# The last layer's first matrix product: the weights' rests times the rounded tokens alone, on the two halves of the array

## The chip, the cores and the metric

The kernel runs on one core of a Trainium2 chip. The metric is the device time of one execution in microseconds. Before the change three runs took 830.72, 834.18 and 835.03 us, the median is 834.18. The profile comes from one more execution, which took 832.38 us; its span, from the first instruction to the last, is 830.2 us.

## The reference, cut to what matters

An image model of two layers on 128 images: a wavelet tokenizer, a long convolution with a mixture of experts (layer 0), and sigmoid attention with a second mixture of experts (layer 1). Between the parts `h` has the shape 128 images x 96 tokens x 64 channels. The change is in the last part, the second mixture:

```python
def _L1_ffn_ref(x, W1, b1, Wg, bg, Wd, bd):       # C = 64, HID = 256, E = 8
    xf = x.reshape(-1, orig_shape[-1])            # 12288 tokens x 64
    H = jax.nn.gelu(xf @ W1 + b1, approximate=False)
    probs = jax.nn.softmax((H @ Wg + bg) / TEMP, axis=-1)
    assign = jnp.argmax(probs, axis=-1)
    out = jnp.zeros_like(xf)
    for e in range(Wd.shape[0]):
        y = H @ Wd[e] + bd[e]
        out = out + jnp.where((assign == e)[:, None], probs[:, e:e + 1] * y, 0.0)
    return out
...
h = h + _L1_attn_ref(_layernorm(h), ...)
h = h + _L1_ffn_ref(_layernorm(h), ...)
```

The product in question is `xf @ W1`: 64 channels to 256 hidden values, in two chunks of 128.

## The kernel before, in words

The kernel has five phases, one after the other: `tokens`, `route`, `experts`, `attention`, `last_layer`. Each has one instruction stream per engine, written out by hand, with semaphores between them. The last three work on groups of 4 images, 384 tokens (`GT`); there are 32 groups (`NG`).

The kernel splits fp32 numbers into a rounded part ("high") and the rest of it ("low"), both of the type `F32R`, and multiplies the parts. The tokens lie in `xs`, 128 partitions x 12288 columns: rows 0 to 63 hold the 64 channels rounded, rows 64 to 127 hold the rests of the same channels. The weights `up2_high` hold W1 rounded, in rows 0 to 63 and once more in rows 64 to 127, and `up2_low` hold W1's rests in both halves in the same way. So one matmul of `up2_high` over all 128 rows of `xs` gives rounded weights times rounded tokens plus rounded weights times rests, and one of `up2_low` gives the weights' rests times the rounded tokens plus the weights' rests times the tokens' rests.

In `last_layer`, `run_bodies` calls a body per group index g and writes some bodies out at both ends; those between run in a loop of two bodies per round. `RUN = (-1, NG + 1, 5, NG - 2)` means: first index -1, last 33, and 5 to 30 in the loop. Within a body, `within(edge, s)` says whether the work that lags s groups behind takes part.

TensorE's body has this order: `up(g)` computes the hidden values of group g+1 (L1653 and L1655, for chunk 0 and then for chunk 1, into the PSUM tiles `la_up0` and `la_up1`); then for the three tiles of 128 tokens of group g come the `down` matmuls (L1674, into `la_y`), a third of a tile at a time, 12 per tile; between them stand `turn_marks` (L1687, a transposition of the marks of the chosen expert into a free corner of `la_up`) and `bias_and_pick` (L1693). `up` first waits for ACT: for the gelu that empties its bank (`activated`) and for the copy of the marks out of it (`marks_copied`).

ACT does the gelu (L1734) and the rounding (L1758) of each chunk, the marks (L1742) and their copy out of PSUM (L1750). DVE does the rests of the hidden values (L1791), the choice of the expert (L1801 to L1807) and the pick (L1815). POOL multiplies by the probability and adds the residual (L1637, L1641), and then raises `finished`. SP issues the DMAs: per body the load of the residual of group g (L1609) and the store of the output of group g-2 (L1612), each behind a wait for `finished`. DMAs of SP go out in the order in which they are written.

In `attention` there are matmuls of 64 rows in pairs, one on rows 0 to 63 and one on rows 64 to 127 (`at_xm`, L1320, and `at_scores`, L1333), and ahead of and behind them `at_ax` matmuls of 96 or 128 rows (L1342, L1370). L344 and L350 are in `tokens`, where 128-row matmuls are followed by some of 64 rows. L1025 to L1048 are in `experts`: `ex_up` and `ex_down` with 128 and with 64 columns of weights. No DMA of the kernel before runs within SBUF in the last layer; the phase `route` has some of 96 KB into `xs`.

Of the kernel before, what the change touches and what calls it, by code (L numbers as in the profile page):

```python
# [6 lines left out]
F32 = mybir.dt.float32  # L7
F32R = mybir.dt.float32r
# [9 lines left out]
D = 64  # L18
# [4 lines left out]
GT = GB * T  # L23
NG = B // GB
# [5 lines left out]
HC = HID // 128  # L30
# [866 lines left out]
def nth_of_parity(g, q):  # L897

    return Half(g + (2 - q))


def within(edge, shift, low=0):

    return edge is None or low <= edge - shift < NG


def at_least(edge, shift, low):
    return edge is None or edge - shift >= low
# [14 lines left out]
def experts(nc, sb, pb, sem, A, P):  # L923
# [4 lines left out]
    with ExitStack() as tmp:  # L928
# [37 lines left out]
        late_gates = ps_misc[:, 256:256 + 2 * T]  # L966
        RUN = (-2, NG + 3, 6, NG - 3)
        WARM_UP = 6
        AHEAD = (NG - 2, NG - 1)

        with nc.Block() as block:
            @block.sync
            def _(sp):
# [9 lines left out]
                def body(g, r, edge):  # L983
# [24 lines left out]
                    if edge == 5:  # L1008
                        for k in range(1, LAST + 1):
                            sp.wait_ge(P["gates_stored"][k], 64)  # L1010
                        with nc.allow_non_contiguous_dma(reason="a few small transposed weights"):
                            for dst, raw in late_loads(A, P):
                                sp.dma_start(dst, raw).then_inc(P["late_loaded"], 16)
                run_rings(sp, body, *RUN)
                for i in range(2):
# [128 lines left out]
            def _(dve):  # L1144
# [8 lines left out]
                def body(g, r, edge):  # L1153
# [32 lines left out]
                    if edge == 2:  # L1186
                        choice_weigh(nc, dve, C, LAST)
                run_rings(dve, body, *RUN)

# [358 lines left out]
def last_layer(nc, sb, pb, sem, A, P):  # L1548
# [4 lines left out]
    with ExitStack() as tmp:  # L1553
        def scratch(name, shape, dt=F32):
            return tmp.enter_context(nc.sbuf_tensor(name, shape, dt))

        hidden = scratch("hidden2", [128, HC * GT])
        hh = [scratch(f"hidden_high{i}", [128, HC * GT], F32R) for i in range(2)]
        hl = [scratch(f"hidden_low{i}", [128, HC * GT], F32R) for i in range(2)]
# [10 lines left out]
        hs = [scratch(f"residual{i}", [128, NT * D]) for i in range(2)]  # L1570
        ps_up = [pb(f"la_up{i}", [128, 512]) for i in range(HC)]
        ps_y = [pb(f"la_y{i}", [128, 1024]) for i in range(NT)]
        upped = sem("la_upped")
        activated = sem("la_activated")
        high = sem("la_high")
# [21 lines left out]
        turned_at = lambda t: ps_up[t % 2][:, GT:GT + 128]  # L1597
        CHOICE = 3
        SHARE = 5
        RUN = (-1, NG + 1, 5, NG - 2)  # L1600

        with nc.Block() as block:
            @block.sync
            def _(sp):
                def body(g, q, edge):
                    if within(edge, 0):
                        if at_least(edge, 0, 2):
                            sp.wait_ge(finished, g - 1)
                        sp.dma_start(tiles(hs[q]), h_tiles[:, bass.ds(g * NT, NT), :]).then_inc(loaded[q], 16)  # L1609
                    if within(edge, 2):  # L1610
                        sp.wait_ge(finished, g - 1)
                        sp.dma_start(out_tiles[:, bass.ds((g - 2) * NT, NT), :], tiles(y[q])).then_inc(stored[q], 16)  # L1612
                run_bodies(sp, body, *RUN)
                for s in stored:
                    sp.wait_ge(s, 16 * (NG // 2))
# [27 lines left out]

            @block.tensor
            def _(pe):
                def up(g, edge):
                    for c in range(HC):
                        if at_least(edge, -1, 1):
                            pe.wait_ge(activated, g * HC + (c + 1))
                        if c == 0 and at_least(edge, 0, 1):  # L1650
                            pe.wait_ge(marks_copied, g * NT - 1)
                        x = P["xs"][:, bass.ds((g + 1) * GT, GT)]
                        nc.tensor.matmul(ps_up[c][:, 0:GT], P["up2_high"][:, c * 128:(c + 1) * 128], x,  # L1653
                                         start=True, stop=False)
                        nc.tensor.matmul(ps_up[c][:, 0:GT], P["up2_low"][:, c * 128:(c + 1) * 128], x,  # L1655
                                         start=False, stop=True).then_inc(upped, 1)

                def down(g, q, t, edge, third):
                    if t == 0:
# [37 lines left out]
                def body(g, q, edge):  # L1697
                    main, mid = within(edge, 0), within(edge, 1)
                    before = None if edge is None else edge - 1
                    up_to = (g + 2) * HC if within(edge, -1) else NG * HC  # L1700
                    first_up = up_to - 1 if within(edge, -1) else up_to
                    if within(edge, -1):
                        up(g, edge)
                    if main:
                        down(g, q, 0, edge, 0)
                    if mid:
                        bias_and_pick(g - 1, 1)
                    if main:
                        down(g, q, 0, edge, 1)
                    if mid:  # L1710
                        turn_marks(g - 1, 2, before, first_up)
                    if main:
                        down(g, q, 0, edge, 2)
                        down(g, q, 1, edge, 0)
                    if mid:
                        bias_and_pick(g - 1, 2)
                    if main:
                        down(g, q, 1, edge, 1)
                        turn_marks(g, 0, edge, up_to)
                        down(g, q, 1, edge, 2)  # L1720
                        down(g, q, 2, edge, 0)
                        bias_and_pick(g, 0)
                        down(g, q, 2, edge, 1)
                        turn_marks(g, 1, edge, up_to)
                        down(g, q, 2, edge, 2)
# [273 lines left out]
```

## Time and profile before

| | |
|---|---|
| time, median of 3 runs | 834.18 us |
| the profiled execution's own time | 832.38 us |
| its span | 830.2 us |
| PE (matmuls), share of the span | 90% |
| DVE | 75% |
| ACT | 60% |
| POOL | 34% |
| granted clock of TensorE, mean | 0.933 |
| last layer, first to last instruction | about 615.5 to 830.2 us |

The shares are means over the five phases. PE and PEld are TensorE's matmuls and its loads of weights; a matmul's duration is modelled and longer than the distance to the next one, since they are pipelined: the distance between two starts is what one of them costs. `128*64` in a row is the number of rows and columns of the array that a matmul uses. A granted clock of 1.00 is 2.4 GHz, one of 0.50 is 1.2 GHz.

### The profile page before, as it was taken

The page shows a single profiled execution, that of the slowest core. Times are in us where ns is not written, and L with a number is a line of the kernel's source. Part 1 is how long each engine was busy: PE and PEld are TensorE (multiplying, and loading weights), DVE is VectorE, ACT ScalarE, POOL GpSimd, SP SyncE. Part 2 cuts the span into 40 slices and gives each one's busy share as a digit, 9 for nine tenths or more (in the row PEclk, how much of TensorE's full clock was granted, in tenths as well). Part 3 has the DMA queues.
Part 4 walks back from the last instruction along what each step waited for, and adds up shares of the span by engine and source line. Part 5 has one row for each costly group of instructions (what it writes and reads, how often), then busy time and mean ns, then how long its engine had stood idle before and what let it go on. Part 6 is the DMA issues. An engine that isn't in the chain of part 4 may idle for free. (4 is left out here: it accounts for less than half of the span.)

```text
span 830.2 us, 20509 instructions
## 1 busy us (share of the span) xinstructions
PE 751.3 (90%) x5954; PEld 602.2 (73%) x5954; DVE 619.2 (75%) x1518; ACT 495.0 (60%) x1160; POOL 279.7 (34%) x411
## 2 busy tenths in 40 slices
PE   6989655689999993899999999999969999999996
PEld 3668555577888882566666666666649999999996
DVE  1786888287888883478777877878747888888886
ACT  4872444266667671667777777777655555555553
POOL 3442664202222224444424242434121223222322
PEclk9999755599999997799999999999969999999999
DMA  9920244413222222112121111111100111111111
GB/s 180 197 45 2 48 101 100 89 24 68 60 59 56 52 55 66 53 40 58 40 57 38 52 43 49 46 47 38 24 20 17 34 28 28 32 34 28 28 37 31
DMA packets 105124, 43.70 MB, mean 53 GB/s; under 512 B 92375, under 2 KB 104235, under 8 KB 105084
## 3 DMA queue, kind: packets, MB, share of 16 engines
q1 hardware_dynamic: 104484, 43.11, 23.5%
q8 instruction: 21, 0.34, 0.2%
q14 instruction: 19, 0.16, 0.1%
q10 hardware_dynamic: 312, 0.08, 0.1%
q0 software_dynamic: 288, 0.02, 0.0%
HBM read 23.51 MB, written 13.37 MB: 44 GB/s over the span
## 5 line engine op out<-in xcount | busy, mean ns | idle before, releaser
L1411 ACT ACTIVATE attn<-at_scores 96x768 f32<-96x768 f32 x128 | 99.7, 803 | 29.4 <-PE at_scores L1333 27.1
L1453 DVE TENSOR_TENSOR xm_low<-at_xm,xm_high 128x384 fp32r<-128x384 f32 x128 | 65.4, 553 | 65.1 <-ACT xm_high L1404 65.1
L105 POOL TENSOR_TENSOR ln_variance<-ln_power,norm_consts 96x4 f32<-96x4 f32 x64 | 12.6, 198 | 275.5 <-DVE ln_power L99 275.5
L1342 PE MATMUL at_ax<-attn,x_tokens 96*64 96x384 f32 x512 | 95.5, 493 | 0.3 <-ACT attn_sum L1435 0.3
L1150 DVE TENSOR_TENSOR gated<-hidden,ex_gate 128x384 f32<-128x384 f32 x128 | 68.5, 550 | 22.7 <-PE ex_gate L1035 19.7
L1674 PE MATMUL la_y<-down_low,hidden_high 128*128 128x256 f32 (+1 forms) x384 | 82.8, 297 | 0.0
L1674 PE MATMUL la_y<-down_high,hidden_high 128*128 128x256 f32 (+1 forms) x384 | 78.2, 285 | 0.5 <-DVE chosen_output L1815 0.5
L1674 PE MATMUL la_y<-down_high,hidden_low 128*128 128x256 f32 (+1 forms) x384 | 77.8, 284 | 0.0
L1113 ACT ACTIVATE hidden<-ex_up,up_bias 128x384 f32<-128x384 f32 x128 | 69.2, 580 | 10.0 <-PE ex_up L1027 7.1
L1458 DVE COPY attn_x<-at_ax 128x384 f32<-128x384 f32 x128 | 67.8, 551 | 5.1 <-PE at_ax L1342 2.7
L1815 DVE TENSOR_REDUCE chosen_output<-la_y 128x64 f32<-128x512 f32 x96 | 66.2, 690 | 7.2 <-PE la_y L1693 2.1
L108 POOL TENSOR_TENSOR ln_rstd<-ln_variance,norm_consts 96x4 f32<-96x4 f32 x64 | 64.6, 1009 | 5.0
L1742 ACT ACTIVATE marks<-logits_now,largest_logit 128x8 fp32r<-128x8 f32 x96 | 28.9, 301 | 57.5 <-DVE largest_logit L1804 57.4
L1674 PEld LDWEIGHTS la_y<-down_high,hidden_high 128*128 128x128 f32 x384 | 62.2, 191 | 0.7 <-issue 0.7
L1632 POOL TENSOR_TENSOR logits_less_max<-logits_now,largest_logit 128x24 f32<-128x24 f32 x32 | 14.9, 464 | 136.9 <-DVE marks L1807 136.9
L1674 PEld LDWEIGHTS la_y<-down_high,hidden_low 128*128 128x128 f32 x384 | 59.7, 190 | 0.0
L1674 PEld LDWEIGHTS la_y<-down_low,hidden_high 128*128 128x128 f32 x384 | 59.6, 192 | 0.0
L1404 ACT ACTIVATE xm_high<-at_xm 128x384 fp32r<-128x384 f32 x128 | 54.8, 482 | 7.9 <-PE at_xm L1320 7.9
L1342 PEld LDWEIGHTS at_ax<-attn,x_tokens 96*64 96x64 f32 x512 | 31.0, 136 | 35.7 <-ACT attn_sum L1435 14.5
L114 DVE SCALAR_TENSOR_TENSOR ln_out<-ln_centred,ln_rstd 96x256 f32<-96x256 f32 x64 | 40.3, 629 | 19.0 <-POOL ln_rstd L108 14.3
L1333 PE MATMUL at_scores<-xm_high,x_high 64*96 64x384 f32 x256 | 49.1, 380 | 1.9 <-DVE xm_low L1453 1.8
L1370 PE MATMUL at_ax<-attn_x,value 128*64 128x192 f32 x512 | 48.7, 332 | 0.7 <-DVE attn_x L1458 0.7
(206 smaller groups left out, 1968.5 us busy)
## 6 DMA issues: line engine op xcount, KB each, us to landing
image<-in_x SPq DMA_DIRECT2D x8, 441.0 KB
xs<-ln_high SPq DMA_DIRECT2D x32, 96.0 KB, 2.3
xs<-ln_low SPq DMA_DIRECT2D x32, 96.0 KB, 2.3
xn_dram<-ln_out SPq DMA_DIRECT2D x32, 96.0 KB, 1.7
xt_dram<-ln_turned SPq DMA_DIRECT2D x64, 48.0 KB, 2.0
wq_raw<-xt_dram SPq DMA_DIRECT2D x32, 96.0 KB, 2.4
wk_raw<-xt_dram SPq DMA_DIRECT2D x32, 96.0 KB, 2.5
x_tokens<-xn_dram SPq DMA_DIRECT2D x32, 96.0 KB, 2.0
```

The lines of the kernel that those rows point to most:

```text
L108: nc.gpsimd.tensor_tensor(L.rstd[q][:, :], L.variance[q][:, :], consts[0][:, 0:L.nb], ALU.pow).then_inc(L.rstd_ready, 1)
L1113: nc.scalar.activation(cols(hidden, c), ps_up[c % 2][:, 0:GT], ACT.Gelu, bias=P["up_bias"][:, c:c + 1]).then_inc(activated, 1)
L1150: nc.vector.tensor_tensor(cols(gated[q], c), cols(hidden, c), ps_gate[c][:, 0:GT], ALU.mult).then_inc(gated_ready, 1)
L1333: last = nc.tensor.matmul(ps_s[b % 2][0:T, bank(s)], x[side(s), b * T:(b + 1) * T], mv, start=(i == 0), stop=(i == 2))
L1342: last = nc.tensor.matmul(ps_x[BANK_OF[b]][side(s), 0:CH * T], xt[q][:, b * D:(b + 1) * D], attn[b][:, s * CH * T:(s + 1) * CH * T], start ...
L1370: last = nc.tensor.matmul(ps_x[0][side(s), 0:GT // 2], P["value"][:, k * D:(k + 1) * D], rhs, start=(k == 0), stop=(k == CH - 1))
L1404: nc.scalar.activation(mh[q][:, k * GT:(k + 1) * GT], ps_m[:, bank(s)], ACT.Copy).then_inc(xm_high, 1)
L1411: nc.scalar.activation(attn[b][:, :].rearrange("p (s n) -> p s n", s=2), ps_s[b % 2][0:T, :].rearrange("p (s n) -> p s n", s=2)[:, :, 0:CH ...
L1453: nc.vector.tensor_tensor(ml[q][:, at], ps_m[:, bank(s)], mh[q][:, at].bitcast(F32), ALU.subtract).then_inc(xm_low, 1)
L1458: nc.vector.tensor_copy(ax[q][:, b * CH * T:(b + 1) * CH * T], ps_x[BANK_OF[b]][:, 0:CH * T]).then_inc(kept, 1)
L1674: last = nc.tensor.matmul(ps_y[t][:, 2 * a:2 * a + b - a], h[q][:, tokens], w[:, c * WIDE + a:c * WIDE + b], start=(i == 0), stop=False, s ...
L1815: nc.vector.tensor_reduce(halves(y[q][:, t * D:(t + 1) * D], 2), ps_y[t][:, :].rearrange("p (s n) -> p s n", s=2)[:, :, 0:256].rearrange(" ...
```

## The change

Per group, `up` now issues first the two matmuls with `up2_high` over all 128 rows, for chunk 0 and chunk 1, and then two matmuls with the weights' rests over 64 rows each: chunk 0 takes rows 0 to 63 of `up2_low` with the rounded tokens in rows 0 to 63 of `xs`, chunk 1 takes rows 64 to 127 of `up2_low` with a copy of the rounded tokens in rows 64 to 127 of a new tile, `rounded_copy`. The product of the weights' rests with the tokens' rests is no longer computed. The copy is made by a DMA per group that SP issues, two groups ahead, into one of two tiles; from the third on it waits until the group that used the tile has been multiplied. TensorE waits for the copy ahead of `up`. The bodies now run from -2 to 33, of which 6 to 29 are in the loop.

```diff
--- before.py
+++ after.py
@@ -1554,6 +1554,7 @@
         def scratch(name, shape, dt=F32):
             return tmp.enter_context(nc.sbuf_tensor(name, shape, dt))
 
+        x_copy = [scratch(f"rounded_copy{i}", [128, GT], F32R) for i in range(2)]
         hidden = scratch("hidden2", [128, HC * GT])
         hh = [scratch(f"hidden_high{i}", [128, HC * GT], F32R) for i in range(2)]
         hl = [scratch(f"hidden_low{i}", [128, HC * GT], F32R) for i in range(2)]
@@ -1570,6 +1571,7 @@
         hs = [scratch(f"residual{i}", [128, NT * D]) for i in range(2)]
         ps_up = [pb(f"la_up{i}", [128, 512]) for i in range(HC)]
         ps_y = [pb(f"la_y{i}", [128, 1024]) for i in range(NT)]
+        x_copied = [sem(f"la_x_copied{i}") for i in range(2)]
         upped = sem("la_upped")
         activated = sem("la_activated")
         high = sem("la_high")
@@ -1597,12 +1599,17 @@
         turned_at = lambda t: ps_up[t % 2][:, GT:GT + 128]
         CHOICE = 3
         SHARE = 5
-        RUN = (-1, NG + 1, 5, NG - 2)
+        RUN = (-2, NG + 1, 6, NG - 3)
 
         with nc.Block() as block:
             @block.sync
             def _(sp):
                 def body(g, q, edge):
+                    if within(edge, -2):
+                        if at_least(edge, -2, 2):
+                            sp.wait_ge(upped, (g + 1) * HC)
+                        sp.dma_start(x_copy[q][D:2 * D, :].bitcast(F32),
+                                     P["xs"][0:D, bass.ds((g + 2) * GT, GT)].bitcast(F32)).then_inc(x_copied[q], 16)
                     if within(edge, 0):
                         if at_least(edge, 0, 2):
                             sp.wait_ge(finished, g - 1)
@@ -1643,17 +1650,19 @@
 
             @block.tensor
             def _(pe):
-                def up(g, edge):
+                def up(g, q, edge):
+                    x = P["xs"][:, bass.ds((g + 1) * GT, GT)]
+                    pe.wait_ge(x_copied[q], nth_of_parity(g + 1, q) * 16)
                     for c in range(HC):
                         if at_least(edge, -1, 1):
                             pe.wait_ge(activated, g * HC + (c + 1))
                         if c == 0 and at_least(edge, 0, 1):
                             pe.wait_ge(marks_copied, g * NT - 1)
-                        x = P["xs"][:, bass.ds((g + 1) * GT, GT)]
                         nc.tensor.matmul(ps_up[c][:, 0:GT], P["up2_high"][:, c * 128:(c + 1) * 128], x,
                                          start=True, stop=False)
-                        nc.tensor.matmul(ps_up[c][:, 0:GT], P["up2_low"][:, c * 128:(c + 1) * 128], x,
-                                         start=False, stop=True).then_inc(upped, 1)
+                    for c, rounded in enumerate((x[0:D, :], x_copy[q][D:2 * D, :])):
+                        nc.tensor.matmul(ps_up[c][:, 0:GT], P["up2_low"][c * D:(c + 1) * D, c * 128:(c + 1) * 128],
+                                         rounded, start=False, stop=True).then_inc(upped, 1)
 
                 def down(g, q, t, edge, third):
                     if t == 0:
@@ -1700,7 +1709,7 @@
                     up_to = (g + 2) * HC if within(edge, -1) else NG * HC
                     first_up = up_to - 1 if within(edge, -1) else up_to
                     if within(edge, -1):
-                        up(g, edge)
+                        up(g, 1 - q, edge)
                     if main:
                         down(g, q, 0, edge, 0)
                     if mid:
```

## Rows read from the trace of the kernel before

**Rows 1.** The page's first part: busy time, share of the span, instructions.

```profile
PE 751.3 (90%) x5954; PEld 602.2 (73%) x5954; DVE 619.2 (75%) x1518; ACT 495.0 (60%) x1160; POOL 279.7 (34%) x411
```

**Rows 2.** Windows, middle of the last layer: busy us per engine, PEclk, DMA, GB/s.

```profile
665.00:800.00 135.00, 135.00 (x1045) 132.03 (x1044) 112.81 (x405) 77.44 (x235) 39.25 (x65) 1.00 0.13 31
```

**Rows 3.** Timeline of PE, last layer: start, us, line, out<-in, shapes, count.

```profile
702.56 0.44 PE L1653 MATMUL la_up<-xs,up_high 128*128 x1
...
708.89 0.44 PE L1653 MATMUL la_up<-xs,up_high 128*128 x1
709.16 0.34 PE L1655 MATMUL la_up<-xs,up_low 128*128 x1
...
709.69 0.40 PE L1674 MATMUL la_y<-down_high,hidden_high 128*128 128x256 f32 x2
709.93 0.40 PE L1674 MATMUL la_y<-down_low,hidden_high 128*128 128x256 f32 x2
...
710.88 0.22 PE L1687 MATMUL la_up<-ident_rounded,marks 128*128 128x128 f32 x1
```

**Rows 4.** Timeline of PE, attention phase.

```profile
480.49 0.34 PE L1320 MATMUL at_xm<-x_low,score_high 64*128 64x384 f32 x2
480.76 1.51 PE L1342 MATMUL at_ax<-attn,x_tokens 96*64 96x384 f32 x8
...
481.46 0.81 PE L1342 MATMUL at_ax<-attn,x_tokens 96*64 96x384 f32 x4
482.20 0.42 PE L1333 MATMUL at_scores<-xm_high,x_high 64*96 64x384 f32 x2
482.46 0.34 PE L1333 MATMUL at_scores<-xm_low,x_high 64*96 64x384 f32 x2
482.64 0.34 PE L1333 MATMUL at_scores<-xm_high,x_low 64*96 64x384 f32 x2
```

**Rows 5.** Line L1342: count, duration min/median/max in ns, first and last start.

```profile
L1342 PE MATMUL at_ax<-attn,x_tokens x512: 483/486/537, 342.5 to 605.0; 96*64 96x384 f32 x171
```

**Rows 6.** Timeline of PE, tokens phase, 128 rows to 64.

```profile
67.04 0.61 PE L344 MATMUL tok_ps<-ident 128*128 128x128 f32 x4
67.58 0.43 PE L350 MATMUL tok_ps<-image 64*128 64x64 f32 x2
```

**Rows 7.** Timeline of PE, expert phase, 128 columns to 64 and back.

```profile
250.64 0.28 PE L1044 MATMUL ex_down<-gate_stage,down_bias 128*128 128x192 f32 x1
250.75 0.25 PE L1046 MATMUL ex_down<-xs,stack_ident 128*64 x1
...
250.93 0.37 PE L1025 MATMUL ex_up<-xs,up_high 128*128 x1
251.13 0.34 PE L1027 MATMUL ex_up<-xs,up_low 128*128 x1
```

**Rows 8.** Timeline of all engines, start of the last layer.

```profile
615.55 0.94 SPq L1609 DMA_DIRECT2D residual<-h_dram  x2
...
615.60 0.66 PE L1653 MATMUL la_up<-xs,up_high 128*128 128x384 f32 x1 [0.83 <-PEq L1286]
...
616.86 0.58 ACT L1734 ACTIVATE hidden<-la_up,up_bias 128x384 f32<-128x384 f32 x1
...
619.32 0.64 PE L1674 MATMUL la_y<-down_high,hidden_high 128*128 128x256 f32 x2
```

**Rows 9.** DMA issues: out<-in, count, KB each, median us to landing.

```profile
xs<-ln_high SPq DMA_DIRECT2D x32, 96.0 KB, 2.3
```

**Rows 10.** Timeline of ACT, last layer.

```profile
709.82 0.57 ACT L1734 ACTIVATE hidden<-la_up,up_bias 128x384 f32<-128x384 f32 x1
```

**Rows 11.** Timeline of POOL, last layer.

```profile
711.32 0.90 POOL L1641 TENSOR_TENSOR chosen_output<-chosen_output,residual 128x192 f32<-128x192 f32 x1
```

**Rows 12.** Timeline of PE, last layer, the last bodies before the loop.

```profile
645.37 0.42 PE L1653 MATMUL la_up<-xs,up_high 128*128 128x384 f32 x1
...
651.83 0.43 PE L1653 MATMUL la_up<-xs,up_high 128*128 x1
```

## The prediction

> **What bounds the kernel now.** I read the page first: TensorE is busy for 90% of the span [rows 1]. That is an average over five phases with different limits, so next I asked for the stretch in which the changed code runs. Over 135 us in the middle of the last layer PE is busy for all of it, at a granted clock of 1.00 (2.4 GHz), DVE for 84%, ACT for 57%, POOL for 29%, and the DMA engines for 13% [rows 2]. So in this phase a nanosecond more or less on TensorE's queue is one in the time, as long as nobody else becomes late. The timeline of PE gives the period: the first `la_up` matmul starts at 702.56 and again at 708.89, so one body of the loop takes 6.33 us [rows 3], and there are 32 groups.
>
> Inside a body the four `la_up` matmuls are what is edited. The first starts at 708.89, the second 0.27 later, and from there to the first `la_y` pair (709.16 to 709.69) are three slots of 0.17 to 0.18 [rows 3]. 384 columns at 2.4 GHz stream for 0.16, and the slot holds that. The first one's slot is 0.10 longer and its modelled duration is 0.44 against 0.34: its weights were loaded with nothing to hide behind, because PE had waited for ACT's copy of the marks. An exposed load of 128 columns of weights is thus worth 0.10 us. From the first `la_up` to the second pair of `la_y` (709.93) it is 1.04 us.
>
> **The change part by part.**
>
> *The arithmetic that goes.* Per group one 384-column slot of 0.17 us leaves, if the two half-height matmuls run together. The attention phase shows that they can: there, matmuls of 64 rows come in pairs on the two halves, and a pair takes the slot of one: 482.46 to 482.64 in the same view, and the first pair at 482.20 is the only one with a longer slot [rows 4]. Taken alone: 30 groups at full clock by 0.17 = 5.1 us less.
>
> *The change of height that comes.* Now PE goes, once per group, from matmuls of 128 rows to two of 64 and back. The kernel before has no such switch in the last layer, so the nearest rows are those of the attention phase, where pairs of 64 rows meet matmuls of 96 or 128 rows. Leaving: the last pair of `at_xm` starts at 480.49, the next matmul, `at_ax`, at 480.76: 0.27 where the stream is 0.16 [rows 4]. Entering: four `at_ax` matmuls start at 481.46 and their last ends at 482.27, so with 0.49 for one [rows 5] the last pair starts at 481.78; a pair takes 0.32, and `at_scores` starts only at 482.20, 0.42 later [rows 4]. That is about 0.10 lost on either side, and behind it a first pair of 0.26 (482.20 to 482.46) instead of 0.17: weights that could not be loaded ahead [rows 4]. Another place has the very step of heights, 128\*128 to 64\*128: the four `L344` matmuls run from 67.04 to 67.65, so the last starts at 67.37, and `L350` starts at 67.58, 0.21 later where those before it follow at 0.11 [rows 6].
>
> There is a row that speaks the other way. In the expert phase a 128\*128 matmul is followed by 128\*64 and the stream goes on: 250.64, 250.75, and on the way back 250.93 to 251.13 is 0.20 instead of 0.17 [rows 7]. A switch by columns, with one tile used, costs 0.03 at most. So the cost of a switch lies between 0.03 and 0.20. I take 0.20 (0.10 of emptying, 0.10 of an exposed load) both ways, since the rows with 64 rows in them all show it.
>
> The Trainium skill says the same in TensorEngine Tiling (Array Packing), Key Properties: "Changing tiling mode (not just tile) drains the TensorE". By that rule the sum is the one below; the rows on 64 rows agree with it at 0.10 us for each drain, the row with 64 columns does not.
>
> *The sum of a body.* High of chunk 0 to high of chunk 1: 0.27 as now. High of chunk 1 to the low pair: 0.27 (rows 4, leaving). Low pair to the first `la_y`: 0.10 exposed load + 0.16 stream + 0.10 emptying = 0.36. First pair of `la_y`: 0.24 as now (709.69 to 709.93) + 0.10 exposed load = 0.34. Together 1.24 to 1.26 against 1.04: +0.21 us per body. Groups 2 to 31 run so at full clock: 30 by 0.21 = +6.3 us. The two first groups stand in the next part.
>
> *The start of the layer.* The upper half's copy is made by a DMA that SP issues when the block begins, and PE now waits for it before its first `la_up`. SP issued its first DMA at 615.55 and PE started at 615.60, ACT's first gelu followed at 616.86, the first `la_y` started at 619.32 [rows 8]. The nearest DMA, 96 KB from SBUF to SBUF of the same shape, takes 2.3 us from issue to landing [rows 9]. So PE starts at about 617.9, 2.3 later. Here the clock is at half: 384 columns at 1.2 GHz are a slot of 0.32. Both highs come before the first low, and behind the highs stand the switch and the load, so that the first gelu starts near 619.4 and the second tile of it only after, by when PE is waiting for both banks; the first `la_y` comes at about 622.3 instead of 619.3. I take +3.0; bounds 1.9 (a shorter landing, a chain that closes up) and 4.0.
>
> *The copies later on* cost nothing. SP reaches the copy for group g+2 behind its wait for `finished`, which POOL gives at 711.32 + 0.90, some 3.3 us into a body [rows 11]; it lands one body ahead of its use, with over 5 us left, on DMA engines that are 13% busy. The wait in PE's queue is met long before; its register work falls in the time in which PE stands at the marks' copy anyway. Without that cover it would be 0.06 per body, 2 us. Behind SP's new wait stand the residual's load and the output's store, needed a body later; POOL has no new work.
>
> *The order of the chunks.* Chunk 0's sum is complete only with the low pair: about 0.9 us after the body's first matmul instead of 0.6. The gelu started at 709.82, 0.93 into the body, since ACT does the marks ahead of it [rows 10]. It comes under 0.1 later, while the matmul that needs its bank (`turn_marks`, 710.88 [rows 3]) comes 0.2 later. Nothing.
>
> *The loop's bounds.* Two more bodies of real work are written out. Such a body took 6.46 us (645.37 to 651.83), one in the loop 6.33 [rows 3, 12]: +0.3, bounds 0 and 0.3.
>
> Sum: 6.3 + 3.0 + 0.3 = +9.6 us. The profiled execution took 832.38 us, which gives 842.0. It is 1.8 under the median of the runs, 834.18, which gives 843.8. I predict 843.
>
> **The rivals.**
>
> *No drain between the heights.* The array takes the half-height loads behind the running matmul, as it does in rows 7, and the pair costs one slot. Then a body loses between 0.11 (0.17 less two switches of 0.03) and 0.17, so 3.3 to 5.1 us go, and start and loop bring 3.3 back: 0.0 to -1.8, a time of 831 to 834, taken as 832. Place: the two switches around `up`. It decides from a switch cost under 0.09 us each. For it: rows 7. Against it: every row with 64 rows. The Trainium skill puts 2x at a contraction of 64 or less (TensorEngine Tiling (Array Packing), Theoretical Speedup), which taken by itself is this rival.
>
> *A drain on one side alone.* One switch costs 0.20, the other 0.03, the slot gives 0.17: +0.06 by 30 = 1.8, with 3.3 of start and loop +5.1: 838. For it: no row has the step from 64 rows back to 128\*128 that follows here. Against it: rows 4 show both sides alike.
>
> *The change doesn't do what it says*: the two halves run one behind the other, since they stream from two different tiles (the pairs of rows 4 each stream from one). Then +0.17 per body more, 5.1 us: 848.
>
> **How the numbers follow.** Full cost both ways 0.66 (843, own range 839 to 846), no drain 0.18 (832), one side 0.10 (838), one behind the other 0.06 (848). The range of 832 to 847 leaves out the last case, the lower half of the second and thin ends: about 0.17. A measurement of this kernel can tell 0.5% from no change, 4.2 us: under 830 or over 838. Faster: 0.05 out of the second case. Same: 0.13 from the second, half of the third, 0.03 of the first's lower end, 0.21 in all. Slower: 0.74.
>
> **What would show it.** On PE's timeline of a body in the loop: low pair starting together (within 0.01), 0.27 behind the second high, 0.36 ahead of the first `la_y`, whose duration is 0.10 longer than now; a period of 6.54. If the pair starts 0.17 behind the second high, the drain is not there and the rival holds; if the two halves start 0.17 apart, the last one does. The start shows in the first `la_up` near 617.9 and the first `la_y` near 622.3. The prediction is wrong if the period is under 6.45 us, or if DVE or ACT become the one for whom PE waits inside the body.

## The result, and the profile after

The changed kernel took 845.66 us (median of 4, 844.14 to 846.36), the kernel before 834.12 beside it. The ratio is 1.0158 with a 95% interval of 1.0137 to 1.0180: slower by 11.4 to 15.0 us. Forecast were 843 and a range of 832 to 847. The profiled execution took 845.51 us, its span is 843.7 (830.2 before).

First the page and the windows after, against [rows 1, 2]. Columns are theirs.

```profile
PE 762.4 (90%) x5954; PEld 595.9 (71%) x5954; DVE 620.5 (74%) x1518; ACT 498.0 (59%) x1160; POOL 272.6 (32%) x411
```

```profile
665.00:800.00 135.00, 134.88 (x983) 120.31 (x982) 107.50 (x381) 74.33 (x220) 31.70 (x60) 1.00 0.19 44
```

PE is as busy as before and has done less in the same 135 us (983 matmuls for 1045), at the same clock. PEld fell from 132.0 to 120.3: there are moments in which no weights can be loaded ahead. POOL's busy time fell by more than its count (65 to 60): its instructions got shorter, and that row turns out to matter.

Next PE's timeline of one body in the loop, the one that answers to [rows 3]:

```profile
708.82 0.61 PE L1661 MATMUL la_up<-xs,up_high 128*128 x2
709.36 0.43 PE L1664 MATMUL la_up<-xs,up_low 64*128 x1
709.37 0.44 PE L1664 MATMUL la_up<-rounded_copy,up_low 64*128 64x384 f32 x1
709.74 0.51 PE L1683 MATMUL la_y<-down_high,hidden_high 128*128 128x256 f32 x2
710.08 0.41 PE L1683 MATMUL la_y<-down_low,hidden_high 128*128 128x256 f32 x2
...
712.59 0.40 PE L1683 MATMUL la_y<-down_high,hidden_high 128*128 128x256 f32 x2
712.91 0.30 PE L1696 MATMUL la_up<-ident_rounded,marks 128*128 128x128 f32 x1
713.05 0.45 PE L1683 MATMUL la_y<-down_low,hidden_high 128*128 128x256 f32 x2
...
715.56 0.62 PE L1661 MATMUL la_up<-xs,up_high 128*128 x2
```

The two halves start together (709.36, 709.37), 0.54 into the body, and the first `la_y` pair follows 0.38 later, with a duration of 0.51 for 0.40. From the first matmul to the second `la_y` pair it is 1.26 us, 1.04 before. All of that was forecast. But the period is 6.74 us (708.82 to 715.56), not 6.54. Another place gives way: at 712.91 stands the first `turn_marks` behind `up` for this group (L1696). The `la_y` pair ahead of it starts at 712.59, its second matmul 0.12 later, and then 0.20 go by; behind `turn_marks` it is 0.14, a load with nothing to hide behind. PE has stood there.

I laid each body's starts side by side, from the same records that the timelines group, and took means over 20 to 22 bodies in the loop. Ns from one start to the next:

| slot | before | after |
|---|---|---|
| high of chunk 0 to the next | 276 | 277 |
| high of chunk 1 to the low pair (before: the two middle slots) | 174 + 176 | 268 + 4 |
| last `la_up` to first `la_y` | 173 | 368 |
| first `la_y` to second | 117 | 224 |
| last `la_y` ahead of `turn_marks`, tile 0 | 120 | 243 |
| `turn_marks` to the next | 102 | 134 |
| everything else | 5205 | 5228 |
| period | 6343 | 6746 |

So +0.22 us of the +0.40 stand in the section that was edited, +0.15 at one wait 4 us behind it. The whole span, cut into stretches (us):

| stretch | before | after | more |
|---|---|---|---|
| up to ACT's table load, where the layer begins | 615.56 | 615.18 | -0.38 |
| from there to the third group's first `la_up` | 10.65 | 14.13 | +3.48 |
| five bodies, written out (before, the fifth in the loop) | 31.95 | 32.27 | +0.32 |
| 24 bodies, mean 6.343 and 6.744 | 152.24 | 161.85 | +9.61 |
| from the last `la_up` body to the end | 19.86 | 20.26 | +0.40 |
| span | 830.2 | 843.7 | +13.5 |

The first line moves by itself: over the runs of this case the layer begins between 614.6 and 618.5, though nothing ahead of it was edited. Below, profiles are therefore compared from that mark on.

The start of the layer, all engines, answers to [rows 8]:

```profile
615.17 4.36 SPq L1611 DMA_DIRECT2D rounded_copy<-xs  x3
...
617.36 1.01 PE L1661 MATMUL la_up<-xs,up_high 128*128 128x384 f32 x2 [2.98 <-DMA rounded_copy<-xs]
...
618.29 0.68 PE L1664 MATMUL la_up<-xs,up_low 64*128 64x384 f32 x1
...
619.01 0.58 ACT L1743 ACTIVATE hidden<-la_up,up_bias 128x384 f32<-128x384 f32 x1 [2.55 <-PE la_up L1664]
...
621.91 0.80 PE L1683 MATMUL la_y<-down_high,hidden_high 128*128 128x256 f32 x2
```

PE waits for the copy, as the brackets say, and starts 2.19 us behind SP's first issue (2.2 for the 2.3 of [rows 9]). The first `la_y` comes 2.6 later than before.

**Who holds `turn_marks`.** It needs the marks, which ACT and DVE make out of the logits, and DVE reaches the logits only behind `hidden_low` of the next group. These are DVE and POOL in the loop, with ACT's rounding of the hidden values (`hidden_high`) on top, after and then before (POOL of before is [rows 11]):

```profile
710.51 0.53 ACT L1767 ACTIVATE hidden_high<-hidden 128x384 fp32r<-128x384 f32 x1
...
710.76 0.69 DVE L1824 TENSOR_REDUCE chosen_output<-la_y 128x64 f32<-128x512 f32 x1 [0.38 <-PE la_y L1702]
711.11 0.60 POOL L1648 TENSOR_TENSOR chosen_output<-chosen_output,residual 128x192 f32<-128x192 f32 x1
...
711.37 0.75 DVE L1800 TENSOR_TENSOR hidden_low<-hidden,hidden_high 128x384 fp32r<-128x384 f32 x1
...
712.43 0.17 DVE L1816 TENSOR_TENSOR marks<-logits_now,largest_logit 128x8 fp32r<-128x8 f32 x1
```

```profile
710.60 0.69 DVE L1815 TENSOR_REDUCE chosen_output<-la_y 128x64 f32<-128x512 f32 x1
711.21 0.55 DVE L1791 TENSOR_TENSOR hidden_low<-hidden,hidden_high 128x384 fp32r<-128x384 f32 x1
...
712.16 0.17 DVE L1807 TENSOR_TENSOR marks<-logits_now,largest_logit 128x8 fp32r<-128x8 f32 x1
```

Before, DVE started first (711.21) and took 0.55; POOL's addition started 0.11 behind it and took 0.90. In the mean over the loop DVE led by 0.16. After, POOL started first (711.11) and took 0.60; DVE started 0.26 behind it and took 0.75. Whoever comes second pays. The marks come 3.61 us into the body instead of 3.27, later by 0.34. Counted from the body's first matmul, in the mean over the loop, `hidden_low` starts 0.22 later than before and POOL's addition 0.14 earlier.

What makes `hidden_low` late is not the hidden values themselves. The rounded values that it reads were there at 711.04 (710.51 + 0.53), 0.33 before it started. DVE was still in the pick of the group before, and `hidden_low` starts 0.61 behind that pick's start in both kernels (710.60 to 711.21, 710.76 to 711.37). The pick waits for PE's `bias_and_pick` (L1702, 0.38 idle), and this stands behind `up` and the first two `la_y` pairs, so it moves by the whole 0.22. Four kernels tell the two paths apart, the last three being experiments of the next section (us later than before, from the body's first matmul, mean over the 24 bodies in the loop):

| | after | full height again | both on one half | longer `up`, no drain |
|---|---|---|---|---|
| PE's `bias_and_pick` | 0.22 | 0.02 | 0.39 | 0.29 |
| ACT's gelu of chunk 0 | 0.13 | 0.03 | 0.14 | 0.05 |
| DVE's `hidden_low` of chunk 0 | 0.22 | 0.03 | 0.39 | 0.29 |

`hidden_low` follows PE's queue and not the gelu.

The Trainium skill has this in SBUF — State Buffer, Who interferes with whom: a DVE instruction with two SBUF inputs contends with a GpSimd one that reads SBUF, and the order in which they start decides who blocks. The trace agrees in who pays. In size, DVE ends 0.41 us behind POOL's end (712.12 against 711.71), 0.14 less than its 0.55 alone.

**The trace of before had it already.** In a body ahead of the loop:

```profile
647.56 0.60 POOL L1641 TENSOR_TENSOR chosen_output<-chosen_output,residual 128x192 f32<-128x192 f32 x1
...
647.67 0.90 DVE L1791 TENSOR_TENSOR hidden_low<-hidden,hidden_high 128x384 fp32r<-128x384 f32 x1
...
649.28 0.30 PE L1687 MATMUL la_up<-ident_rounded,marks 128*128 128x128 f32 x1
```

Here POOL comes first in the kernel before, DVE takes 0.90, and PE's slots at `turn_marks` are 264 + 138 ns where a body without the wait has 120 + 60. That, 0.22 us, is what made a body written out 6.46 instead of 6.24 (the first one, which has no addition yet, took 6.242). After, these bodies took 6.44 to 6.47 as well: POOL's addition ends 2.79 us into the body as before, so DVE's `hidden_low`, though it starts 0.22 later, ends at 3.2 us as before. The 0.22 of `up` take the place of PE's wait, whose slots went down to about 120 + 64.

The loop of after has one body that shows the opposite: in its third, POOL's addition started behind DVE's `hidden_low` (2.80 us into the body, DVE at 2.54). There `hidden_low` took 0.55, the slots at `turn_marks` are 120 + 102, and the body took 6.56 us:

```profile
677.65 0.55 DVE L1800 TENSOR_TENSOR hidden_low<-hidden,hidden_high 128x384 fp32r<-128x384 f32 x1
...
677.90 0.75 POOL L1648 TENSOR_TENSOR chosen_output<-chosen_output,residual 128x192 f32<-128x192 f32 x1
```

### The profile page after: what moved, and what is told of

It reads as the page before. It is cut to its first block and busy times, and to the rows that moved or that the text cites. A ratio compares the mean times of both kernels' runs of the same rounds, so it can differ in the third digit from the quotient of the medians.

```text
span 843.7 us, 20499 instructions
## 1 busy us (share of the span) xinstructions
PE 762.4 (90%) x5954; PEld 595.9 (71%) x5954; DVE 620.5 (74%) x1518; ACT 498.0 (59%) x1160; POOL 272.6 (32%) x411
## 5 line engine op out<-in xcount | busy, mean ns | idle before, releaser
L1342 PE MATMUL at_ax<-attn,x_tokens 96*64 96x384 f32 x512 | 95.5, 493 | 0.3 <-ACT attn_sum L1435 0.3
L1683 PE MATMUL la_y<-down_high,hidden_high 128*128 128x256 f32 (+1 forms) x384 | 81.8, 295 | 0.7 <-DVE chosen_output L1824 0.7
L1683 PEld LDWEIGHTS la_y<-down_high,hidden_high 128*128 128x128 f32 x384 | 59.9, 191 | 6.8 <-issue 6.8
L1342 PEld LDWEIGHTS at_ax<-attn,x_tokens 96*64 96x64 f32 x512 | 31.0, 136 | 35.7 <-ACT attn_sum L1435 14.5
```

The source lines that it names most:

```text
L1342: last = nc.tensor.matmul(ps_x[BANK_OF[b]][side(s), 0:CH * T], xt[q][:, b * D:(b + 1) * D], attn[b][:, s * CH * T:(s + 1) * CH * T], start ...
L1683: last = nc.tensor.matmul(ps_y[t][:, 2 * a:2 * a + b - a], h[q][:, tokens], w[:, c * WIDE + a:c * WIDE + b], start=(i == 0), stop=False, s ...
```

## The experiments

The theory as it stood: *heights* cost 0.22 per body; a *meeting* of DVE with POOL's addition costs 0.15; the start costs 3. The rivals: the 0.18 not forecast come from the wait for the copy and the new order; or from the copy's traffic; or from the drain itself reaching further than its neighbours. In each profile "period" is the mean over 24 bodies in the loop, and "start" is the stretch from ACT's table load to the third group's first `la_up`. The diffs are cut to what matters, and arguments that stay the same are shortened.

**Full height again.** After, but the low products over 128 rows; copies, wait and order of chunks stay.

```diff
-for c, rounded in enumerate((x[0:D, :], x_copy[q][D:2 * D, :])):
-    matmul(ps_up[c], P["up2_low"][c * D:(c + 1) * D, ...], rounded, ...)
+for c in range(HC):
+    matmul(ps_up[c], P["up2_low"][:, ...], x, ...)
```

> The changed kernel with its two low matmuls back at full height (128 rows of the rests' weights, 128 rows of tokens); the copies, TensorE's wait for them, the order high, high, low, low and the new loop bounds stay. If the switch of height is what the loop pays (0.22 us per body) and the DVE/POOL collision follows from it, the period falls from 6.75 to 6.34 us and the time to 837.5 us: the time before, 834.1, and 3.1 to 3.5 for the start. If the order of the chunks (the first gelu comes later) or the copies' DMAs cost something in the loop, the period stays at 6.45 to 6.5 and the time is 841.

837.43 us, ratio 1.0055 [1.0037, 1.0073]; period 6.396; start 12.53. Its PE timeline, up to the first `la_y`:

```profile
707.66 0.61 PE L1661 MATMUL la_up<-xs,up_high 128*128 x2
708.11 0.51 PE L1664 MATMUL la_up<-xs,up_low 128*128 x2
708.46 0.40 PE L1683 MATMUL la_y<-down_high,hidden_high 128*128 128x256 f32 x2
```

0.80 us to the first `la_y`, as before, and `hidden_low` is back at 0.55. Wait, copies and order together cost 0.05 per body (0.03 without a single body of 6.84), and not the missing 0.18. At the start the wait costs 1.9 of the 3.5.

**Both low products on one half.** Rows 0 to 63 for both chunks, one behind the other, and no copy and no wait.

```diff
-sp.dma_start(x_copy[q][D:2 * D, :] ...)
-pe.wait_ge(x_copied[q], nth_of_parity(g + 1, q) * 16)
-for c, rounded in enumerate((x[0:D, :], x_copy[q][D:2 * D, :])):
-    matmul(ps_up[c], P["up2_low"][c * D:(c + 1) * D, ...], rounded, ...)
+for c in range(HC):
+    matmul(ps_up[c], P["up2_low"][0:D, ...], x[0:D, :], ...)
```

> The changed kernel with both low matmuls on rows 0 to 63, one behind the other, so without the copies, their DMAs and TensorE's wait. The switch theory: two drains and two exposed loads as in the changed kernel and one slot of 0.17 us more per body, period 6.9 us in the loop, and the start is back where it was (3.1 to 3.5 us less): 847.5 us. If the cost comes from the copy (its DMA, a second tile streamed) and not from the height, the period is 6.34 and the time about 834.

845.82 us, ratio 1.0149 [1.0111, 1.0187]; period 6.774.

```profile
709.30 0.62 PE L1655 MATMUL la_up<-xs,up_high 128*128 x2
709.85 0.61 PE L1658 MATMUL la_up<-xs,up_low 64*128 x2
710.38 0.51 PE L1677 MATMUL la_y<-down_high,hidden_high 128*128 128x256 f32 x2
```

1.08 us to the first `la_y`, where after has 0.92: pairing the halves does save a slot (0.16). The two switches stay, so they don't belong to the copy. The slots at `turn_marks` (142 + 118 ns) show only 0.04 more than before here: with `up` 0.39 longer than before, `hidden_low` comes late enough to be held less (602 ns in the mean over both chunks, 673 after). The meeting is a matter of when, not of how much.

**POOL's addition later.** After, and POOL waits until DVE has written the `hidden_low` in question.

```diff
+if within(edge, -1):
+    pool.wait_ge(low, (g + 1) * HC + 1)
```

> The changed kernel, but POOL's addition of the residual waits until DVE has written the rests of the next group's first chunk (hidden_low). If the 0.15 us per body by which TensorE waits at the turning of the first tile's marks comes from DVE's hidden_low standing still while POOL adds (785 ns instead of 550), hidden_low falls to 550 ns, that wait goes, the period falls from 6.75 to 6.59 and the time by 3.5 to 4 us to 842. If it comes from the later gelu of chunk 0, the time stays at 845.7.

843.39 us, ratio 1.0129 [1.0093, 1.0165]; period 6.601, 0.14 less than after. POOL and DVE:

```profile
710.09 0.55 DVE L1802 TENSOR_TENSOR hidden_low<-hidden,hidden_high 128x384 fp32r<-128x384 f32 x1
...
710.72 0.60 POOL L1650 TENSOR_TENSOR chosen_output<-chosen_output,residual 128x192 f32<-128x192 f32 x1 [0.64 <-DVE hidden_low L1802]
```

Kept apart, both take their short time, 0.55 and 0.60, and the slots at `turn_marks` are 124 + 95 ns again. The end of the kernel took 0.8 more and the five bodies ahead of the loop 0.4 more, and in time the two intervals overlap with that of after; the period shows the effect and the time alone would not. The gelu of chunk 0 comes no earlier than in after, so its lateness is not what costs the 0.15.

**The addition cut short.** After, but POOL adds 8 of 192 columns, so most of the residual is left out of the output.

```diff
-tensor_tensor(y[q][:, :], y[q][:, :], hs[q][:, :], ALU.add)
+tensor_tensor(y[q][:, 0:8], y[q][:, 0:8], hs[q][:, 0:8], ALU.add)
```

> The changed kernel with POOL's addition of the residual cut to 8 of its 192 columns (the rest of the residual is left out of the output); nothing waits for anything new. If POOL's addition is what holds DVE's hidden_low up (785 ns instead of 550) and through it TensorE, hidden_low is at 550, the wait at the first tile's turning of marks goes and the period is 6.57 to 6.60 us: 841 to 842 us. If another thing holds DVE, hidden_low stays near 785 and the time at 845.

841.15 us, ratio 1.0099 [1.0066, 1.0133]; period 6.598. Grouped rows of 665 to 800 us:

```profile
L1800 DVE TENSOR_TENSOR hidden_low<-hidden,hidden_high 128x384 fp32r<-128x384 f32 x40 | 22.1, 553 | 0.0
...
L1648 POOL TENSOR_TENSOR chosen_output<-chosen_output,residual 128x8 f32<-128x8 f32 x20 | 4.0, 202 | 2.9
```

No wait was added and no order changed; only POOL's instruction is shorter, and the same 0.15 us go. Two edits with nothing in common but the meeting give the same period.

**A longer `up` with no drain.** The kernel before, with two more matmuls of full height at the head of `up` (384 and 128 columns), whose product is overwritten.

```diff
+if c == 0:
+    matmul(ps_up[c][:, 0:GT], P["up2_low"][:, 128:256], x, start=True, stop=True)
+    matmul(ps_up[c][:, 0:128], P["up2_low"][:, 128:256], x[:, 0:128], start=True, stop=True)
```

> The kernel before with two matmuls more at the head of up, of full height, 384 and 128 columns, whose result the next one overwrites: 0.23 us more for TensorE per body, no switch of height, no copy. If lateness of TensorE alone makes DVE's hidden_low meet POOL's addition, the period rises by more than the 0.23 us: to 6.72, hidden_low to 750 ns or more, and the time to 846. If the collision needs something else of the change, the period is 6.57 and the time 841.

844.33 us, ratio 1.0133 [1.0098, 1.0168]; period 6.781. Grouped rows of 665 to 800 us:

```profile
L1796 DVE TENSOR_TENSOR hidden_low<-hidden,hidden_high 128x384 fp32r<-128x384 f32 x40 | 26.9, 672 | 0.0
...
L1641 POOL TENSOR_TENSOR chosen_output<-chosen_output,residual 128x192 f32<-128x192 f32 x20 | 12.0, 600 | 2.9
```

The `up` section is 0.29 longer than before, and the slots at `turn_marks` went from 120 + 102 to 241 + 136: +0.155 on top, with no change of height, no copy and no new wait. DVE's 672 and POOL's 600 are those of after (673, 607). So the second cost hangs on the length of `up`, not on how it came about.

**The low pair first.** After, with the two halves ahead of the two full-height products, so that the switch from 128 rows falls into PE's wait for the marks' copy.

```diff
+    pe.wait_ge(activated, (g + 1) * HC)
+    pe.wait_ge(marks_copied, g * NT - 1)
 for c, rounded in enumerate((x[0:D, :], x_copy[q][D:2 * D, :])):
...
+                     rounded, start=True, stop=False)
+for c in range(HC):
+    nc.tensor.matmul(ps_up[c][:, 0:GT], P["up2_high"][:, c * 128:(c + 1) * 128], x,
+                     start=False, stop=True).then_inc(upped, 1)
```

> The changed kernel with the low pair ahead of the two high matmuls, so that the switch to 64 rows falls where TensorE stands still anyway at the head of a body (0.22 us from the last la_y to la_up, and an exposed load). If a drain and a wait run side by side, only the switch back remains: from the first la_up to the first la_y 0.83 us instead of 0.92, the exposed load behind it goes too, and the period falls from 6.75 to 6.40 (the DVE/POOL collision goes with it, since TensorE is late by 0.05 alone): 837 us. If the drain comes on top of the wait, the period is 6.5 and, with the collision, 6.65: 840 to 843.

837.46 us, ratio 1.0056 [1.0034, 1.0077]; period 6.424.

```profile
706.87 0.43 PE L1661 MATMUL la_up<-xs,up_low 64*128 x1
706.87 0.44 PE L1661 MATMUL la_up<-rounded_copy,up_low 64*128 64x384 f32 x1
707.24 0.61 PE L1664 MATMUL la_up<-xs,up_high 128*128 x2
707.69 0.40 PE L1683 MATMUL la_y<-down_high,hidden_high 128*128 128x256 f32 x2
```

To the first `la_y` it is 0.82 in this body and 0.84 in the mean, against 0.92 after and 0.80 before, and the `la_y` pair has its short slot back. One switch is hidden; the other costs about what the saved slot gives. `hidden_low` takes 554 ns, so the meeting is gone as well: 0.32 per body by one change of order.

**The start alone.** After, with the first two groups' low products at full height and without copies.

```diff
-if within(edge, -2):
+if within(edge, -2) and at_least(edge, -2, 2):
...
+rows = slice(c * D, (c + 1) * D) if copied else slice(0, 2 * D)
```

> The changed kernel, but the first two groups take the low matmuls at full height without a copy, so no DMA stands ahead of TensorE's first la_up. If the start is the wait for the copy and what hangs on it, the stretch from the table load to the third group's first la_up falls from 14.1 to 11 us or less and the time from 845.7 by 3 us to 842.5; the loop stays at 6.75 us per body. If the start is hidden behind something else, the time stays.

841.90 us, ratio 1.0104 [1.0078, 1.0129]; start 10.79 for 14.13 (10.65 before), period 6.751. Between these two profiles the start's share is 3.3 us, and it adds to the rest. Not all of it is the copy's. The kernel with POOL's addition later has the very start of after, and it took 12.93 us there for 14.13. TensorE's granted clock, at 0.50 when the layer begins, rose to 1.00 later in after than in the others: 12.1 us behind the table load, against 9.0 in that run, 8.3 before and 8.1 here. So some 1.2 us of the 3.3 go with the moment of that rise, and what the change itself costs at the start lies between 2.3 and 3.5.

**The wait for the marks split.** The kernel before: chunk 0 waits for one copy less, since its bank is free one tile earlier.

```diff
-if c == 0 and at_least(edge, 0, 1):
-    pe.wait_ge(marks_copied, g * NT - 1)
+if at_least(edge, 0, 1):
+    pe.wait_ge(marks_copied, g * NT - 2 + c)
```

> The kernel before with one wait split: ahead of chunk 0's first la_up matmul TensorE waits only for the copy of the marks that shares chunk 0's PSUM bank, and ahead of chunk 1's for the one in its own. If TensorE's 0.09 us of standing and the exposed load of 0.10 us at the head of a body are due to that wait alone, the period falls from 6.34 to 6.15 and the time from 834.1 by 5.5 us to 828.5. If DVE's chain to the marks is as late as TensorE, the wait moves to the turning of the marks and the time stays within 1 us.

829.15 us, ratio 0.9952 [0.9930, 0.9975]; period 6.258. PE's timeline has two bodies side by side: in one the first `la_up` still has its long slot, in the next it is gone.

```profile
703.59 0.44 PE L1653 MATMUL la_up<-xs,up_high 128*128 x1
703.87 0.34 PE L1655 MATMUL la_up<-xs,up_low 128*128 x1
...
709.85 0.34 PE L1653 MATMUL la_up<-xs,up_high 128*128 x1
710.02 0.34 PE L1655 MATMUL la_up<-xs,up_low 128*128 x1
```

**POOL later in other kernels: two misses.** The wait of POOL, added to the split wait, and to the low pair first with the first two groups at full height and without copies. This last kernel has no run without POOL's wait, so it is compared with the low pair first.

> The kernel before with the split wait for the marks and POOL's addition behind DVE's hidden_low. The bodies written out take 6.46 us in the kernel before and one in the loop 6.34; if that is the collision too, they fall and the time goes 0.5 to 1 us under the split wait's alone (829.2 against 832.6 of its baseline, ratio 0.9952): ratio 0.994. If POOL's later end holds something up, it is 0.996 or above.

> The low pair first, the first two groups without a copy, and POOL's addition behind DVE's hidden_low: the three together. If each removes what it was found to cost, 845.7 less 8.6, 3 and about 0.5: 833.5, level with the kernel before at 834.1. If the parts overlap, 836 to 838.

The first took 835.23 us, ratio 1.0029 [1.0014, 1.0043], period 6.456 for 6.258; the second 840.05, ratio 1.0079 [1.0055, 1.0102], period 6.493 for 6.424. Both periods got longer by it, and the second kernel is slower than the 837.46 of the low pair first though its start is 2.7 shorter (10.83 for 13.53). DVE's groups in the second, 665 to 800 us, show the new wait:

```profile
L1829 DVE TENSOR_REDUCE chosen_output<-la_y 128x64 f32<-128x512 f32 x62 | 42.0, 677 | 8.7 <-DMA out<-chosen_output 8.7
```

The store of the output goes out behind `finished`, which POOL now gives later, and DVE's pick two groups on has to wait until that store has read its buffer: 8.7 us in the stretch, 0.3 before. In these kernels the meeting had been gone already, so there was nothing to set against it.

**The store taken off that path.** The split wait, and the sum is written over the residual and stored from there, SP issuing the stores ahead of the loads; then the same with POOL later.

```diff
-tensor_tensor(y[q], y[q], hs[q], ALU.add).then_inc(finished, 1)
+tensor_tensor(hs[q], y[q], hs[q], ALU.add).then_inc(finished, 1)
...
-dve.wait_ge(stored[q], nth_of_parity(g - 2, q) * 16)
+dve.wait_ge(finished, g - 1)
```

> The kernel before with the split wait, and the sum of output and residual written over the residual and stored from there, so that DVE's pick waits for POOL and no longer for the output's DMA. If the pick of the first tile stood close behind the store, it gains a little: ratio 0.993 to 0.995. If not, it is the split wait's 0.9952.

> The same with POOL's addition behind DVE's hidden_low. With the store off the path POOL's later end holds nobody up (0.49 us was lost to the store's DMA per body, in part on TensorE, when only the addition was moved: 1.0029), and no addition lies over hidden_low: period 6.17 to 6.2 us, ratio 0.992. If the marks' own chain on DVE and ACT is the limit, it is at the split wait's 0.995.

828.28 us, ratio 0.9945 [0.9924, 0.9965], and 829.02, ratio 0.9954 [0.9937, 0.9971]; both periods are 6.233. With the store off the path POOL's wait does no harm (DVE's pick has no idle time put down to a DMA), which bears out the reading above. It brings nothing either, since `hidden_low` takes 554 and 553 ns: DVE comes first in both. The split wait is what beats the kernel before; what the store adds to it (0.9945 against 0.9952) is inside the intervals.

## Why the prediction was right or wrong

- *The halves run together, the switches cost their full price both ways*: as forecast in mechanism and size. Forecast +0.21 us per body in the edited section, measured +0.22; 277, 268 and 368 ns against 0.27, 0.27 and 0.36, and 0.34 from the first `la_y` pair to the second (709.74 to 710.08) as forecast. The rivals without a drain, with one drain, and with halves in sequence all fell by the same rows.
- *The loop body as a whole*: mis-sized, +0.21 forecast, +0.40 measured, and this is the step that failed. The sum of a body costs a longer `up` at its own length, and the effect of that length on the other engines is a term put at nothing without a reason. "The order of the chunks. Nothing" looked at ACT's gelu alone, and of the gelu it was right: it came 0.13 later and harmed nobody. What was missed runs over DVE: `bias_and_pick` stands behind `up`, DVE's pick waits for it, and `hidden_low` behind the pick came 0.22 later, fell behind POOL's addition and was held by 0.2 to 0.3 us. So the marks came 0.34 later and PE waited 0.15. The prediction's last sentence had named the place as what would make it wrong: DVE becoming the one for whom PE waits. Some 0.02 to 0.05 more come with wait, copies and order (the full-height run), against "the copies later on cost nothing".
- *The start*: +3.0 forecast, +3.5 measured, within the bounds 1.9 and 4.0. PE started at 617.36 (forecast 617.9), the first `la_y` at 621.91 (622.3). What was left out is the clock: it rose from 0.50 to 1.00 at 623.8 before and at 627.3 after, so the first `la_y` matmuls of the layer ran longer at half. With the earlier rise of the run with POOL later, the same start is +2.3. So the match with 3.0 is in part luck: the clock's moment alone moves it by 1.2, and why it rose earlier in that run is open.
- *The loop's bounds*: +0.3 forecast. One body more ahead of the loop went from 6.33 to 6.47, +0.14; together with the four others it is +0.32, but the reason was misread. A body written out is not slow by being written out; it held the very meeting that the change then brought into the loop, and after the change such a body (6.46) is quicker than one in the loop (6.74).
- *The sum*: 9.6 forecast, 13.5 between the profiled spans. The 3.9 between them are 24 times 0.19 in the loop (4.6), plus 0.5 at the start and 0.2 at the end, less 1.0 for the five written-out bodies (forecast 5 times 0.21 and 0.3, measured 0.32), less 0.4 by which the layer began earlier.

Not shown: why in the kernel before POOL came first in the written-out bodies and second in the loop; why the bodies of the split wait's kernel alternate between two forms; what of the 0.05 in the full-height run is the wait and what the order of chunks; and how much of the 3.5 at the start comes by the change and how much by the clock's moment.

## What to carry to other kernels

A change that lengthens one engine's section moves the moments at which the others meet. Before costing it at its own length, list which pairs of DVE and POOL instructions overlap and which starts first, since the loss of a lead of 0.16 us was worth 0.15 us per body here. When bodies of one kind differ in the trace of before (6.24, 6.46, 6.33), find the reason; it is often the next bottleneck. Put a change of height where the engine waits anyway: that, one edit of order, recovered 0.32 of 0.40 us per body.

## What the runs showed of the hardware

- A switch between 128 and 64 rows, both with 128 columns, cost 0.10 us each way, and the load behind it, which nothing hides, 0.10 more (268 and 368 ns for slots of 0.17). Beside a wait the drain cost nothing: in the low-first kernel it is 244 ns from the last `la_y` to the first `la_up`, and 243 in the full-height one, which has no switch there.
- DVE's 128x384 subtraction and POOL's 128x192 addition, both with two inputs in SBUF, took 0.55 and 0.60 us apart from each other. The one that started second paid. In the kernel after, DVE came second 27 times and took 0.67 to 0.91, ending 0.41 to 0.42 behind POOL's end. In the kernel before, POOL came second 25 times and took 0.73 to 0.98, ending 0.46 behind DVE's end. So over all these overlaps the second one ended 0.14 less than its own length behind the first. The profile shows no wait for it, only a longer duration.
